# Gating inside the sequence pipeline, and 76 tiles of one expert each, in place of all eight experts for every token

**Profiler page.** One profiled execution on the slowest core, in us unless ns is written; L12 is line 12 of the kernel. 1 busy time (PEld: TensorE's weight loads), 2 busy tenths in 40 slices (PEclk: granted clock), 3 DMA queues, 4 the chain that ended last, 5 costly groups with the idle time before them and its releaser, 6 DMA issues. The chain is left out here.

```text
span 3009.7 us, 68826 instructions
## 1 busy us (share of the span) xinstructions
PE 2891.8 (96%) x24883; PEld 2335.6 (78%) x24883; DVE 1955.4 (65%) x4273; ACT 1201.9 (40%) x2406; POOL 903.2 (30%) x1190
## 2 busy tenths in 40 slices
PE   7959999999999999999999999999999868999999
PEld 7847788788888788887888887878888646777777
DVE  4435666666666666666666666666665637888888
ACT  3325554444454545554445545455544310000000
POOL 3124333333333333333333333333333300100000
PEclk9979999999999999999999999999999978999999
DMA  8530000000000000000000000000000002111110
GB/s 277 171 123 5 16 18 18 15 22 15 15 15 15 15 15 19 15 18 15 22 15 15 15 15 15 15 19 15 19 11 18 14 17 81 37 36 35 35 35 31
DMA packets 76732, 100.40 MB, mean 33 GB/s; under 512 B 8632, under 2 KB 63264, under 8 KB 76416
## 3 DMA queue, kind: packets, MB, share of 16 engines
q1 hardware_dynamic: 52720, 73.19, 7.7%
q10 hardware_dynamic: 21552, 20.12, 1.9%
q0 software_dynamic: 2400, 6.26, 0.7%
HBM read 62.08 MB, written 28.51 MB: 30 GB/s over the span
## 5 line engine op out<-in xcount | busy, mean ns | idle before, releaser
L782 DVE RECIPROCAL den<-banks 128x256 f32<-128x256 f32 (+1 forms) x288 | 482.3, 1675 | 103.9 <-PE banks L1046 66.8
L510 POOL TENSOR_TENSOR probs<-probs,tri 128x512 f32<-128x512 f32 x256 | 326.1, 1278 | 373.0 <-ACT probs L605 372.8
L530 POOL TENSOR_TENSOR ot_lo<-ot_f,ot_hi 128x256 fp32r<-128x256 f32 x256 | 174.9, 683 | 606.9 <-ACT ot_hi L612 606.9
L1437 DVE SCALAR_TENSOR_TENSOR acc<-banks,hot,acc 128x256 f32<-128x256 f32 (+1 forms) x483 | 233.5, 484 | 36.5 <-PE banks L1516 18.2
L603 ACT ACTIVATE probs<-banks 128x768 f32<-128x768 f32 x256 | 207.6, 811 | 124.0 <-PE banks L1046 85.1
L812 DVE TENSOR_TENSOR rs_sb<-banks,tri 128x512 f32<-128x512 f32 x256 | 165.0, 686 | 126.9 <-PE banks L1062 125.2
L1019 PE MATMUL banks<-qt,kt 64*128 64x256 f32 (+1 forms) x2048 | 237.9, 350 | 7.1 <-ACT probs L603 6.9
L776 DVE TENSOR_TENSOR xt_lo<-banks,xt_hi 128x273 fp32r<-128x273 f32 x192 | 77.7, 432 | 256.2 <-ACT xt_hi L582 253.5
L1019 PEld LDWEIGHTS banks<-qt,kt 64*128 64x128 f32 x2048 | 177.0, 186 | 66.7 <-issue 44.6
L605 ACT ACTIVATE probs<-probs 128x768 f32<-128x768 f32 x256 | 216.2, 845 | 7.5
L1046 PE MATMUL banks<-probs,v 128*64 128x256 f32 (+1 forms) x2048 | 218.6, 334 | 0.6 <-ACT v L630 0.4
(11 more groups left out here) (260 smaller groups left out, 7473.0 us busy)
## 6 DMA issues: line engine op xcount, KB each, us to landing
patch<-patches SPq DMA_DIRECT2D x49, 384.0 KB, 4.3
eh<-h_ret SPq DMA_DIRECT2D x68, 128.0 KB, 2.0
out_rows<-acc ACTq DMA_DIRECT2D x68, 128.0 KB, 1.7
h_out<-h SPq DMA_DIRECT2D x32, 256.0 KB
h_ret<-h_out SPq DMA_DIRECT2D x32, 256.0 KB
h_img<-emb ACTq DMA_DIRECT2D x49, 128.0 KB, 3.4
ewT<-w_ewT SPq DMA_DIRECT2D x8, 512.0 KB, 3.9
h_in<-h_img SPq DMA_DIRECT2D x32, 128.0 KB
```

Of the source, the lines that this page charges most:

```text
L510: nc.gpsimd.tensor_tensor(diag, diag, tri[:, None, None, :].to_broadcast([P, 2, 2, P]), ALU.mult).then_inc(prob_done, 1)
L530: nc.gpsimd.tensor_tensor(ot[1][:, u, 0:QM], ot_f[:, k % 2, :], ot[0][:, u, 0:QM].bitcast(F32), ALU.subtract)\
L782: nc.vector.reciprocal(den[:, k % 2, 0:w], OD_BANK[k % 2][:, w:2 * w]).then_inc(inv_done, 1)
L1437: nc.vector.scalar_tensor_tensor(out=acc[0:r, k, :], in0=EBK[e // 2][0:r, (e % 2) * D:(e % 2 + 1) * D], scalar=hot[0:r, k, e:e + 1], in1=( ...
```

**Old kernel.**

| what | value |
|---|---|
| median of 3 runs | 3007.82 us (3007.75 to 3008.47) |
| the profiled execution's own time, and its span | 3011.5 us, 3009.7 us |
| TensorE busy | 2891.8 us (96%) |
| VectorE busy | 1955.4 us (65%) |
| ScalarE busy | 1201.9 us (40%) |
| GpSimd busy | 903.2 us (30%) |
| TensorE's granted clock over the span | 0.981 of full speed |

**Task.**

```python
h = tokens(x), txt joined                                   # 32 x 273 x 256
h = h + windowed_softmax_attention(layernorm(h))            # 16 heads, 4 key heads, soft cap
h = h + low_rank_ffn(layernorm(h))                          # 256 -> 64 -> 1024 -> 64 -> 256
h = h + retention_with_group_norm(layernorm(h))             # 16 heads of 16
xt = layernorm(h).reshape(-1, 256)                          # 8736 tokens
idx = argmax(xt @ gate_w + gate_b, axis=-1)                 # one expert of 8 a token
all_out = einsum('td,edh->teh', xt, expert_w) + expert_b    # 8 experts
out = all_out[t, idx[t]] @ out_w + out_b
h = h + out
```

**Patch.** In stage 2, part O of a turn goes on after the residual sum: the rows are normalised there (a fourth layer norm), transposed, multiplied with the gate's weights (in f32, no longer in halves), and the argmax is made a one-hot mask. Matmuls with a triangle and with ones count the tokens per expert, which gives every token its place in its expert's region of a DRAM array `rows`. A row holds the sum, the normalised token and the token's number (516 values). GpSimd sends the three chunks of a sequence there by indirect DMAs. The order of all engines and the table of banks are new.

Stage 3 writes zero rows behind each region's end, works out for 76 tiles which expert and which place each has, and runs them through four buffers: load 128 rows, transpose, split into halves, six matmuls of 256 columns with that one expert's weights (the column is read from a table into a register), one f32 matmul for the bias, add to the sum, and an indirect DMA of GpSimd that writes each row to its token's place in the output.

```diff
+ROW = 2 * D + 4
+REGION = B * S + P
+TILES = -(-((B * S + NE * (P - 1)) // P) // 4) * 4
-        h_ret = nc.dram_tensor("h_ret", (B * S, D), F32, kind="Internal").ap()
+        rows = nc.dram_tensor("rows", (NE * REGION + P, ROW), F32, kind="Internal").ap()
...
# stage 2, GpSimd
+                def send(o):
+                    pool.wait_ge(spot_done, o + 1)
+                    nc.gpsimd.tensor_tensor(token[:, :], token[:, :], length[:, :], ALU.add).then_inc(numbered, 1)
+                    for c, (t, r) in enumerate(CH):
+                        nc.gpsimd.indirect_dma_start(rows[:, :], bass.IndirectOffsetOnAxis(ap=spot_u[0:r, c:c + 1], axis=0), row[0:r, c, :], None)\
+                            .then_inc(sent, 16)
...
# stage 2, VectorE
+                def choose(i):
+                    full(dve, "lg", i)
+                    nc.vector.tensor_tensor(logit[:, :, :], Y[BANK["lg"]][:, 0:3 * NE].rearrange("p (c e) -> p c e", c=3),
+                                            gate_b[:, None, :].to_broadcast([P, 3, NE]), ALU.add).then_inc(y_free[BANK["lg"]], 1)
...
+                def place(i, o):
+                    full(dve, "px", i)
+                    px = Y[BANK["px"]][:, 0:4 * NE].rearrange("p (c e) -> p c e", c=4)
+                    nc.vector.tensor_tensor(spot[:, :, :], px[:, 0:3], region[:, None, :].to_broadcast([P, 3, NE]), ALU.add)
...
+                    nc.vector.tensor_copy(spot_u[:, :], spot_f[:, :]).then_inc(spot_done, 1)
...
# stage 2, TensorE (besides ln_transpose(4, o, i))
+                def gating(i):
+                    read(pe, "ln4b", i, "lg")
+                    free("lg", i)
+                    for c in range(3):
+                        for k in range(2):
+                            last = mm(Y[BANK["lg"]][:, c * NE:(c + 1) * NE], xt4[:, k, c * P:(c + 1) * P], gate[:, k, :],
+                                      start=(k == 0), stop=(k == 1))
+                    filled(last, "lg")
+
+                def counts(i, o):
+
+                    pe.wait_ge(hot_done, o + 1)
+                    free("px", i)
+                    px = Y[BANK["px"]][:, 0:4 * NE].rearrange("p (c e) -> p c e", c=4)
+                    r = CH[2][1]
+                    mm(px[:, 1:4], ones_r[:, :], hot[:, 0:1, :].to_broadcast([P, 3, NE]), start=True, stop=False, skip_group_check=True)
...
# stage 3, SyncE
+                def load(g, k):
+                    later(sp, out_sent[k], 16 * g)
+                    first = sp.value_load(place_i[0:1, bass.ds(4 * g + k, 1)], min_val=0, max_val=NE * REGION)
+                    sp.dma_start(tile[:, k, :], rows[bass.ds(first, P), :]).then_inc(tile_in[k], 16)
...
# stage 3, GpSimd
+                def send(g, k):
+                    pool.wait_ge(out_done, 4 * g + k + 1)
+                    nc.gpsimd.indirect_dma_start(out[:, :], bass.IndirectOffsetOnAxis(ap=tile[:, k, 2 * D:2 * D + 1].bitcast(U32), axis=0),
+                                                 tile[:, k, 0:D], None, bounds_check=B * S - 1, oob_is_err=False).then_inc(out_sent[k], 16)
...
# stage 3, VectorE
+                def low(g, k):
+                    dve.wait_ge(hi_done, 4 * g + k + 1)
+                    nc.vector.tensor_tensor(x_lo[:, k % 2, :, :], XB[k % 2][:, 0:2 * P].rearrange("p (c t) -> p c t", c=2),
+                                            x_hi[:, k % 2, :, :].bitcast(F32), ALU.subtract).then_inc(lo_done, 1)
+
+                def add(g, k):
+                    dve.wait_ge(out_ps, 4 * g + k + 1)
+                    nc.vector.tensor_tensor(tile[:, k, 0:D], OB[k % 2][:, 0:D], tile[:, k, 0:D], ALU.add).then_inc(out_done, 1)
...
# stage 3, TensorE
+                def turn_x(g, k):
+                    t = 4 * g + k
+                    pe.wait_ge(tile_in[k], 16 * g + 16)
+                    later(pe, lo_done, t - 1)
+                    for c in range(2):
+                        last = nc.tensor.transpose(XB[k % 2][:, c * P:(c + 1) * P], tile[:, k, D + c * P:D + (c + 1) * P], ident[:, :])
+                    last.then_inc(x_ps, 1)
+
+                def experts(g, k, column):
+                    t = 4 * g + k
+                    pe.wait_ge(lo_done, t + 1)
+                    later(pe, out_done, t - 1)
+                    terms = [(x, m, c) for x, m in ((x_hi, moe[0]), (x_hi, moe[1]), (x_lo, moe[0])) for c in range(2)]
+                    for n, (x, m, c) in enumerate(terms):
+                        mm(OB[k % 2][:, 0:D], x[:, k % 2, c, :], m[:, c, bass.ds(column, D)], start=(n == 0), stop=False)
+                    mm(OB[k % 2][:, 0:D], one[0:1, :], bias[0:1, bass.ds(column, D)], start=False, stop=True).then_inc(out_ps, 1)
+
+                def step(g, k):
+                    column = pe.value_load(column_i[0:1, bass.ds(4 * g + k, 1)], min_val=0, max_val=(NE - 1) * D)
+                    if k < 3:
+                        turn_x(g, k + 1)
+                    elif not isinstance(g, int) or g < GROUPS - 1:
+                        turn_x(g + 1, 0)
+                    experts(g, k, column)
```

More of the change, by code:

```diff
@@ L333, in build @@
             h2 = sb2("h2", [P, 3, D])
[L334 to L338, removed]
+            row = sb2("row", [P, 3, ROW])
+            h_out = row[:, :, 0:D]
+            st = {n: sb2(f"ln_st{n}", [P, 3, 6]) for n in (1, 2, 3, 4)}
+            mv = {n: sb2(f"ln_mv{n}", [P, 3, 2]) for n in (1, 2, 3, 4)}
+            ve = {n: sb2(f"ln_ve{n}", [P, 3]) for n in (1, 2, 3, 4)}
+            rs = {n: sb2(f"ln_rs{n}", [P, 3]) for n in (1, 2, 3, 4)}
             xn = {n: sb2(f"xn{n}", [P, 3, D]) if n == 2 else h_in for n in (1, 2)}
@@ L342, in build @@
             xn[3], xt[3] = xn[2], xt[2]
+            xn[4] = row[:, :, D:2 * D]
+            xt4 = sb2("xt4", [P, 2, 3 * P])
+            at = xt4[:, :, 0:SP]
+            logit = sb2("logit", [P, 3, NE])
+            best = sb2("best", [P, 3])
+            rank8 = sb2("rank8", [P, NE])
+            hot = sb2("hot", [P, 3, NE], F32R)
+            tri_r = sb2("tri_r", [P, P], F32R)
+            ones_r = sb2("ones_r", [P, P], F32R)
+            spot = sb2("spot", [P, 3, NE])
+            spot_f = sb2("spot_f", [P, 3])
+            spot_u = sb2("spot_u", [P, 3], U32)
+            token = sb2("token", [P, 3])
+            length = sb2("length", [P, 3])
             qt = sb2("qt", [P, NP, SP])
@@ L534, in turn @@
                     a, b, o = i - 1, i - 2, i - 3
+                    if A:
+                        mask(i, 1)
                     if F:
                         attention_lo(a, 8)
+                    if O:
+                        ln_pow(4, o)
                     if L:
@@ L644, in ret_values, with gate_in @@
                     cp.then_inc(y_free[BANK["rv2"]], 1)
+                def gate_in(i):
+                    for k, half_ in enumerate("ab"):
+                        full(act, f"ln4{half_}", i)
+                        nc.scalar.activation(xt4[:, k, 0:S], Y[BANK[f"ln4{half_}"]][:, 0:S], ACT.Copy).then_inc(y_free[BANK[f"ln4{half_}"]], 1)
                 def norm_out(o):
@@ L870, in turn @@
                         ln_lo(1, i + 1, i)
+                    if R:
+                        ln_lo(3, b, i)
+                    if O:
+                        dve.wait_ge(hres_in, 32 * o + 32)
+                        add_rows("ret", i, h_out, h_out)
+                        read(dve, "ret2", i)
+                        ln_stats(4, h_out)
                     if A:
@@ L924, in turn @@
                         rs_mask(i, 5)
+                        rs_mask(i, 6)
+                        rs_mask(i, 7)
+                    if L:
+                        ln_apply(1, i + 2, h_in)
+                    if F:
+                        full(dve, "u2", i)
+                        nc.vector.tensor_copy(qf[:, :], Y[BANK["u2"]][:, 0:SP]).then_inc(y_free[BANK["u2"]], 1)
                     if A:
@@ L952, in turn @@
                         group_scale(i, b)
+                nc.vector.memset(row[:, :, 2 * D:ROW], 0.0).then_inc(zeroed, 1)
+                nc.vector.memset(length[:, :], float(S)).then_inc(zeroed, 1)
                 dve.wait_ge(zeroed, ZEROED)
@@ L1331, in build @@
-            NB = B * S // (2 * P)
-            LAST = B * S - 2 * P * NB
+            moe = [sb3(f"moe_{n}", [P, 2, NE * D], F32R) for n in ("hi", "lo")]
+            bias = sb3("bias", [1, NE * D])
+            one = sb3("one", [1, P])
+            pad = sb3("pad", [P, ROW])
+            pad_id = sb3("pad_id", [P, 1])
+            number = sb3("number", [P, TILES])
+            ends = sb3("ends", [P, NE])
+            ends_i = sb3("ends_i", [P, NE], I32)
+            held = sb3("held", [P, NE])
@@ new lines, in build @@
+            upto = sb3("upto", [P, NE, NE])
+            until = sb3("until", [P, NE])
+            passed = sb3("passed", [P, TILES, NE])
+            expert = sb3("expert", [P, TILES])
+            since = sb3("since", [P, TILES])
+            place_i = sb3("place_i", [P, TILES], I32)
+            column_i = sb3("column_i", [P, TILES], I32)
```

(163 more changed lines are left out.)

511 lines of the change are left out of this document (206 added, 305 removed), and 17 rows, old and new, of the table USES.

**After the run.** Change in run time: -1.8%.

| what | value |
|---|---|
| median of 4 runs | 2954.10 us (2953.21 to 2959.81) |
| before, measured beside it | 3008.09 us |
| ratio | 0.9824, 95% interval 0.9808 to 0.9839 |
| the profiled execution's own time, and its span | 2953.2 us, 2951.3 us |
| TensorE's granted clock over the span | 0.924 (0.981 before) |

The kernel is 54 us faster, at 2954 us; 2865 us was forecast, with a range up to 2945 us. The two traces split the 58 us between their spans as follows. The borders are the first and last VectorE reciprocal of the attention (it is in every turn), the first transfer of stage 3 and its first tile's matmul.

The account below looks back on a forecast made before the run. The prediction took TensorE to bound nearly all of the kernel. From 3008 us it took 255 for stage 3, added 112 for the turns and 10 for the final turn: 2875 us, lowered to 2865, range 2785 to 2945.

Parts of the forecast that it names:

- 10 us that it took off without a row: Whole kernel: the sum of 2875 us was lowered to 2865 us because the gating work may overlap better.
- a gain of more than 2%: Whole kernel: the outcome called faster, given a chance of 0.95, with same at 0.01 and slower at 0.04.
- The loop: Stage 3: 76 tiles at 3.3 us each, 250 us; with 25 us of tables and padding 275 us, saving 255 us.
- the round trip through four buffers: Stage 3: load, transpose, split, multiply, add and scatter take 13 us with four buffers, so 3.3 us a tile.
- A turn: Stage 2: six transposes, six gating and five counting matmuls, near 4.3 us, taken as 3.5 us; 112 us over 32 turns.
- That a turn takes 64 us: Stage 2 before the change: a 64 us window holds 64 score matmuls, one sequence's count, so a turn takes about 64 us.
- The pipeline's end: End of stage 2: the final turn's longer serial chain adds 10 us.
- The start of stage 3: Stage 3 before its tiles: computing tables and writing padding take 25 us.
- The way in which it could have ended slower: GpSimd's 128-row scatters hold a tile to 5.5 us and a turn to 6 us more: about 3,120 us; slower 0.04.

**Why the prediction was wrong.**

The main cause of the measured outcome: the loop over the tiles became 224 us shorter, from 513.8 to 289.8 us, but the gating that moved into the sequence pipeline lengthened that by 156 us (134.3 us in the turns, 22.0 us while it runs empty), and stage 3 takes 10 us longer to come to its first tile. That leaves the 54 us that were measured (58 us between the two spans). And the loop didn't give what it could, because TensorE ran it at a granted clock of 0.50. The prediction had the direction right, and the trade of a shorter loop against longer turns. It mis-sized four terms of its sum: 40 us in the loop, 22 us in the turns, 12 us at the end of the pipeline, and 10 us that it took off without a row, 84 of the 89 us between 2865 and 2954. It was also too sure: it gave a gain of more than 2% a chance of 0.95, and the gain was 1.8%.

**The loop: 3.3 us a tile forecast, 3.81 us measured; this was the step that failed.** The prediction took TensorE's time for a tile, at most 2.7 us, from matmuls that ran at full clock, and put the round trip through four buffers at 13 us, without asking at which clock the new mix of matmuls would run. It ran at 0.50: a tile held TensorE 3.05 us, and the round trip was 14.6 us, two tiles' TensorE work of 6.2 us among it. That 2.7 came so near to 3.05 is luck: matmuls overlap, so their added durations are too much for full clock, where a tile held TensorE about 1.7 us (47.15 us of work for 27.6 tiles, with eight buffers and the bias over 128 rows). The transfers of the round were sized too low as well: 2.0 us for the load and 1.7 us for the store were taken from the loop before, and 2.67 and 3.65 us were measured. TensorE's gaps were no more than 2.4 us of the 14.6. Two runs took the two parts away one after the other. With eight buffers in place of four TensorE had no gap from 2700 to 2850 us, the loop fell to 242.9 us, and the clock stayed at 0.50. With eight buffers and the bias matmul done over 128 rows, 127 of them zeros, the clock was 1.00, the loop 151.2 us and the kernel 2815.0 us, 139 us faster than the changed kernel. So an f32 matmul of one row, a detail for which the prediction had no term of its own, kept the engine, in this mix of matmuls, at half its clock for the whole loop. With four buffers the bias over 128 rows alone gave 27 us of the 40, at a clock of 0.81: there, for most of the loop, TensorE waited 4.3 to 4.5 us after every third tile and had 0.50 again right behind the wait. The gaps of the round trip and the one-row matmul both weigh, and neither edit alone gives what both give.

That gaps alone were not the reason is also seen from the other side. Two unused matmuls of 512 columns added to every tile, with eight buffers, raised the clock to 1.00, and the kernel took 2855.0 us instead of 2911.4: faster with more to do. The Trainium skill, page "TensorE: Matmul & The Clock Gate", Part 1, says that "the default state is throttled, and activity releases the throttle". These runs agree with the sentence in so far as work raised the clock, but a TensorE that the trace shows busy for 50.00 of 50.00 us stayed at 0.50; the busy share in a profile did not tell which level would be granted.

**A turn: 3.5 us more forecast, 4.42 us measured.** The prediction priced seventeen small matmuls by the row of one transpose (286 ns each, which makes 4.9 us and not the 4.3 us that it wrote) and took 3.5 us for overlap. That TensorE bounds the turns and that its added time falls straight on them was right. Doubling the six new transposes alone made a turn 1.33 us longer for 1.06 us of work. Doubling all of the gating cost 189 us, more than its work, and the clock over the turns fell to 0.96 with it. By the timeline the added matmuls take 1.06 us (transposes), 1.33 us (gating) and 0.89 us (counting), 3.28 us together, so the estimate was close for the work itself. TensorE's waits for VectorE in the turns come to about half a microsecond more a turn than before (16.4 us in 23 turns against 5.2 us in 25). Some 0.6 us of a turn stays open; the new order changes much at once and was not tried without the gating. That a turn takes 64 us was misread from a window too short to count it (69.0 us by first and last starts); nothing in the sum hung on it.

**The pipeline's end: 10 us forecast, 22 us measured.** While the pipeline runs empty TensorE was busy 9.4 us longer than before (87.6 against 78.2 us) and idle 12.6 us longer, at a clock of 0.75 over that stretch (0.80 before). The last sequence's chain (statistics, transposes, gating, argmax, counting, places, scatter) has little to hide behind there; what the chain and the clock each cost was not taken apart.

**The start of stage 3: 25 us forecast, 25.2 us measured.** This was right.

**The way in which it could have ended slower did not come.** It was that GpSimd's scatters take so long that a tile needs 5.5 us and a turn 6 us more. GpSimd was busy 0.985 us for each, and they landed 2.5 us after the issue in the median, 3.65 us on the loop's chain. With eight buffers and the clock at 1.00 the loop went on at 1.8 us a tile with the same scatters.

**What to carry to other kernels.**

When a stage gets fewer and smaller matmuls, do not price them at the clock of the stage that they replace. Here one matmul of one row in each tile went with half the clock, 0.50, while every record said that TensorE was busy, and zeros in 127 more rows gave the clock back; so look at the granted clock of the stretch first. Work that moves from a tail into a pipeline bounded by TensorE is paid in every turn (here some 4.4 us in each of 31), so count its price per turn times the turns before the saving at the end. Look at few buffers and at the clock together: here eight buffers gave 43 us, the wider bias matmul 28 us, and both 139 us.

**What was unexpected of the hardware.**

- TensorE, busy without a gap for 150 us, kept a granted clock of 0.50 beside one 1 x 128 by 1 x 256 f32 matmul a tile. With 128 rows in its place, 127 of them zeros, it had 1.00 in nearly all of the loop (0.95 over its 151 us).
- In the pipeline the granted clock over 5 us fell to 0.66 right behind 24 records of 8-column matmuls (2.7 us), though TensorE was busy throughout. In the changed kernel, with half as many, it was 1.00 over the turns.
- A scatter of 128 rows of 1 KB took GpSimd 0.985 us and landed in 2.5 us (medians); one of 2 KB rows landed in 3.2 us.
